# Weaving the two layers of an expert network on TensorE, block by block

### Which function is being tuned?

```python
for r in range(R):                                   # R = 4 rounds, E = 4 experts
    flat = cur.reshape(-1, h)                        # 2048 tokens x 128
    logits = flat @ Wg[r] + bg[r]
    vals, idx = jax.lax.top_k(logits, 2)
    w = jax.nn.softmax(vals, axis=-1)
    cw = jnp.sum(jax.nn.one_hot(idx, E) * w[..., None], axis=1)
    hmid = jax.nn.gelu(jnp.einsum('nh,ehf->enf', flat, W1) + b1[:, None, :])   # 128 -> 512
    y = jnp.einsum('enf,efh->enh', hmid, W2) + b2[:, None, :]                  # 512 -> 128
    cur = cur + jnp.einsum('ne,enh->nh', cw, y).reshape(b, s, h)
...
x = x + jnp.tanh(g_ffn[0]) * _L0_ffn_ref(_layernorm(x), ...)
```

### Which lines change?

TensorE's order of work inside a unit changes. For all units but the first and the last two, one block of `up(u + 1)` (three products) is followed by one block of `down(u)` (three products), four times. The small products of the routing stand in the middle, after two blocks of each. No product is added or taken away; the queues of the other engines are not touched.

```diff
--- before.py
+++ after.py
@@ -1383,12 +1383,12 @@
                 tr(CWT(q), cw[:, 0:n, :, :].rearrange("p i e t -> p (i e t)"),
                    ident[:, :]).then_inc(job_mm if q < 2 else cwT_done, 1)
 
-            def up(u):
+            def up(u, blocks=range(NF)):
 
                 e, i = u % E, u // E
                 c = i % NC
                 pe.wait_ge(x_split, i + 1)
-                for k in range(NF):
+                for k in blocks:
                     w = slice(e * F + k * P, e * F + (k + 1) * P)
                     if u >= 1:
                         pe.wait_ge(gelu_done, NF * (u - 1) + k + 1)
@@ -1396,19 +1396,20 @@
                     mm(ps[:, k, :], w1_hi[:, w], x_lo[:, c, :], start=False, stop=False)
                     mm(ps[:, k, :], w1_lo[:, w], x_hi[:, c, :], start=False, stop=True).then_inc(w1_done, 1)
 
-            def down(u):
+            def down(u, blocks=range(NF)):
                 e = u % E
                 if u >= 2:
                     pe.wait_ge(y_read, u - 1)
                 yb = ps[:, YB + u % 2, :]
-                for k in range(NF):
+                for k in blocks:
                     w = slice((e * NF + k) * D, (e * NF + k + 1) * D)
                     pe.wait_ge(lo_done, NF * u + k + 1)
                     hh, hl = h_hi[:, u % 2, k, :], h_lo[:, u % 2, k, :]
                     mm(yb, w2_hi[:, w], hh, start=k == 0, stop=False)
                     mm(yb, w2_hi[:, w], hl, start=False, stop=False)
                     m = mm(yb, w2_lo[:, w], hh, start=False, stop=k == NF - 1)
-                m.then_inc(y_done, 1)
+                if NF - 1 in blocks:
+                    m.then_inc(y_done, 1)
 
             def down_half(h):
 
@@ -1500,7 +1501,14 @@
             transpose_x(2)
             for u in range(UNITS):
                 i = u // E
-                if u + 1 < UNITS:
+                woven = 1 <= u < UNITS - 2
+                if woven:
+                    for k in range(NF // 2):
+                        up(u + 1, range(k, k + 1))
+                        if u < 2 and k == 0:
+                            moved(pe, last_on[YB + u])
+                        down(u, range(k, k + 1))
+                elif u + 1 < UNITS:
                     up(u + 1)
                 if u == 0:
                     project_o(B - 1)
@@ -1515,9 +1523,13 @@
                     transpose_weights(CWT_AT[u])
                 if u % E == 1 and i > STEPS - NC:
                     transpose_cur(i - 1 - (STEPS - NC))
-                if u < 2:
-                    moved(pe, last_on[YB + u])
-                if u + 1 < UNITS:
+                if woven:
+                    for k in range(NF // 2, NF):
+                        up(u + 1, range(k, k + 1))
+                        down(u, range(k, k + 1))
+                elif u + 1 < UNITS:
+                    if u < 2:
+                        moved(pe, last_on[YB + u])
                     down(u)
             down_half(0)
             down_half(1)
```

### Where does the old version spend its time?

How to read it: one execution, slowest core, us unless ns; L and a number is a source line. 1 busy time by engine, 2 the same in 40 slices (tenths; PEclk the granted TensorE clock), 3 DMA queues, 4 the chain that set the end, 5 groups by cost and what they waited for, 6 DMA issues and landing times.

```text
span 464.9 us, 8783 instructions
## 1 busy us (share of the span) xinstructions
PE 451.3 (97%) x2856; PEld 354.8 (76%) x2856; DVE 366.3 (79%) x729; ACT 360.0 (77%) x742; POOL 70.0 (15%) x109
## 2 busy tenths in 40 slices
PE   8988998899999999999999999999999999999996
PEld 6665766677877788878878887888788878888885
DVE  6987989988888779767876887688768876887776
ACT  5766877497878779877987798779877887787883
POOL 7928966125000000000000000000000000000000
PEclk9999999999999999999999999999999999999999
DMA  6690000050020200400030013002200310023001
GB/s 164 199 191 15 1 6 14 1 183 2 1 91 2 91 2 2 182 1 1 25 159 1 1 49 135 0 1 80 104 0 0 119 66 1 0 69 138 24 0 45
DMA packets 12892, 25.18 MB, mean 54 GB/s; under 512 B 4615, under 2 KB 8496, under 8 KB 10800
## 3 DMA queue, kind: packets, MB, share of 16 engines
q1 hardware_dynamic: 9408, 22.23, 13.7%
q0 software_dynamic: 2784, 2.18, 2.5%
q10 hardware_dynamic: 656, 0.23, 0.2%
HBM read 22.82 MB, written 1.18 MB: 52 GB/s over the span
## 4 chain that ended last, share of the span: by engine, by line
PE 85%; DVE 7%; issue 3%; ACT 2%; POOL 1%; DMA 1%; SPq 0%; DVEq 0%; POOLq 0%; ACTq 0%
PE ps L1408 13%; PE ps L1410 13%; PE ps L1409 13%; PE ps L1395 12%; PE ps L1397 12%; PE ps L1396 12%; PE ps L1275 2%; DVE least L902 2%; PE ps L1261 1%; PE ps L1297 1%; DVE rT_sb L918 1%; PE ps L1303 1%; DMA x_sb<-in_x_dram 1%; PE ps L1362 1%; DVE below L911 1%
## 5 line engine op out<-in xcount | busy, mean ns | idle before, releaser
L953 DVE TENSOR_TENSOR h_lo<-g_sb,h_hi 128x512 fp32r<-128x512 f32 x256 | 170.1, 688 | 76.3 <-ACT h_hi L818 76.3
L811 ACT ACTIVATE g_sb<-ps,cols 128x512 f32<-128x512 f32 x256 | 174.1, 691 | 41.4 <-PE ps L1397 40.8
L818 ACT ACTIVATE h_hi<-g_sb 128x512 fp32r<-128x512 f32 x256 | 155.5, 638 | 0.0
L1408 PE MATMUL ps<-h_hi,w_hi 128*128 128x512 f32 x252 | 102.4, 406 | 0.1
L1395 PE MATMUL ps<-x_hi,w_hi 128*128 128x512 f32 x256 | 101.0, 395 | 0.0
L1397 PE MATMUL ps<-x_hi,w_lo 128*128 128x512 f32 x256 | 100.1, 391 | 0.0
L1396 PE MATMUL ps<-x_lo,w_hi 128*128 128x512 f32 x256 | 99.7, 390 | 0.0
L1410 PE MATMUL ps<-h_hi,w_lo 128*128 128x512 f32 x252 | 99.6, 395 | 0.0
L1409 PE MATMUL ps<-h_lo,w_hi 128*128 128x512 f32 x252 | 99.4, 394 | 0.0
L1408 PEld LDWEIGHTS ps<-h_hi,w_hi 128*128 128x128 f32 x252 | 47.3, 188 | 14.0 <-issue 2.7
L1397 PEld LDWEIGHTS ps<-x_hi,w_lo 128*128 128x128 f32 x256 | 48.0, 188 | 11.4
(11 more groups left out here) (126 smaller groups left out, 374.5 us busy)
## 6 DMA issues: line engine op xcount, KB each, us to landing
cwb_even<-cw_rows SPq DMA_DIRECT2D x8, 1024.0 KB, 5.4
cwb_odd<-cw_rows SPq DMA_DIRECT2D x8, 1024.0 KB, 5.0
w_hi<-in_L_ffn_W_dram POOLq DMA_DIRECT2D x2, 1024.0 KB, 10.8
w_in<-in_L_ffn_W_dram SPq DMA_DIRECT2D x1, 1024.0 KB, 5.5
x_sb<-in_x_dram SPq DMA_DIRECT2D x3, 256.0 KB, 5.4
out_dram<-xn SPq DMA_DIRECT2D x3, 256.0 KB, 2.5
ctxT<-in_ctx_dram SPq DMA_DIRECT2D x3, 115.5 KB, 5.2
v_st<-v_sb SPq DMA_DIRECT2D x14, 19.2 KB
```

Of the source, the lines that this page charges most:

```text
L811: nc.scalar.activation(g_sb[:, k, :], ps[:, k, :], ACT.Gelu_apprx_tanh, bias=b1_c[:, e * NF + k:e * NF + k + 1]).then_inc(gelu_done, 1)
L818: nc.scalar.activation(h_hi[:, u % 2, k, :], g_sb[:, k, :], ACT.Copy).then_inc(hi_done, 1)
L953: nc.vector.tensor_tensor(h_lo[:, u % 2, k, :], g_sb[:, k, :], h_hi[:, u % 2, k, :].bitcast(F32), ALU.subtract).then_inc(lo_done, 1)
L1408: mm(yb, w2_hi[:, w], hh, start=k == 0, stop=False)
```

### How fast was the old version?

| | us |
|---|---|
| time before, median of 3 runs | 466.62 (466.54 to 467.97) |
| the profiled execution's own time | 466.59 |
| its span, first to last instruction | 464.9 |
| TensorE (PE) busy | 451.3 (97%) |
| VectorE (DVE) busy | 366.3 (79%) |
| ScalarE (ACT) busy | 360.0 (77%) |
| granted TensorE clock, mean | 0.999 |

### What did the forecast say?

TensorE was taken to bound the expert part, its product count unchanged; stalls of 1.2 us at six wide routings and perhaps 0.6 us at two narrow ones, about 8.4 us, led to 475.5 us, range 469 to 480.

### Faster or slower?

Change in run time: +2.0%.

| | before | after |
|---|---|---|
| time, median, us | 466.74 (466.54 to 467.97) | 475.68 (475.14 to 477.46) |
| ratio to before | | 1.0198, 95% interval 1.0183 to 1.0214 |
| the profiled execution's own time, us | 466.59 | 475.14 |
| its span, us | 464.9 | 473.4 |
| TensorE busy | 451.3 (97%) | 453.6 (96%) |

The account below looks back on a forecast made before the run.

Parts of the forecast that it names:

- The count of products: TensorE in the expert part: a unit's 24 products run without a gap, 5.56 us per unit; the change takes nothing off.
- The two corrections: First-layer product spacing: 1 to 2.5 us more if the quicker second half is lost, up to 6 us less if spread.
- its rival: All products: the weave brings quicker spacing everywhere and the routing chain costs little, about 462 us; chance of faster 0.07.
- The size of the wait: TensorE at each of six wide routings: stands still about 7.67 - 6.74 + 0.25 us, 1.2 us.
- the distance before: Old order, a unit's last first-layer block to the next unit's first second-layer block: 60 products apart, 13.9 us.
- the narrow routings: TensorE at each of the two narrow routings: stands still perhaps 0.6 us.

### Why was the prediction right?

The prediction, 475.5 us in a range of 469 to 480, held: 475.68 us were measured, 2.0% slower than before (ratio 1.0198, interval 1.0183 to 1.0214).

**The main cause.** At each wide routing (one for two chunks of tokens; six of the eight) TensorE stands still for 1.05 us in the second layer, because the woven order asks for a unit's first split hidden block 30 products after the last first-layer block of the unit before it, where the old order left 48 products between the two. On the way lies a chain that takes 7.67 us in both kernels: VectorE's subtractions and routing steps, the gate's tanh at the head of ScalarE's queue, and only then the next unit's GELU, rounding and subtraction. Before, this chain was hidden; now it is about one microsecond too long. With the weave kept and only the tanh put one unit later in ScalarE's queue, the kernel took 466.55 us (0.9997 of the time before, 0.9987 to 1.0006): with that one place in the queue changed, the whole loss is gone.

**The count of products bounds the rest.** The prediction said that the change takes nothing off TensorE's path, as it keeps the products and their spacing. An ordinary woven unit takes 5.55 us against 5.56 us before. Woven only in the 37 units away from the routings, the kernel took 467.18 us; woven only in the 24 units at them (the unit of each routing's tanh and the two behind it), 475.75 us, the whole loss. The two corrections that the prediction held ready (1 to 2.5 us more if the quicker spacing of some products were lost, up to 6 us less if it spread) did not come about, nor did its rival, a kernel of about 462 us through quicker spacing everywhere.

**The size of the wait.** Forecast were 1.2 us for each of six wide routings: the chain of 7.67 us, less the 6.74 us from the start of the block's GELU to the moment when the second layer wants the result, and 0.25 us for restarting. Eight units with a wide routing take 46.76 us against 45.55 us, 1.21 us more. Each term came out: in the woven trace the GELU starts at 261.40, and without a wait the second layer would have gone on at 268.17, 6.77 us later; the stalled product starts 0.15 us after the subtraction's end, and the next one 0.08 us later than usual. This distance could be counted in the trace before: 30 products of about 0.232 us, less the time in which the block becomes visible to ScalarE.

**A reading that missed: the distance before.** The prediction put 60 products, 13.9 us, between the block at which the chain starts and the second-layer product at which it ends, in the old order. There are 48: in the trace before, the block's last product starts at 300.69 and the product that uses the end of the chain at 312.04, 11.35 us later. The chain began late there, with a GELU at 301.95, 1.26 us behind that product (0.43 us in the woven kernel), and its subtraction ended at 309.62, so there were 2.42 us of slack. The slip did not reach the forecast, because only the 30 products of the woven order enter the sum. The same 2.42 us lead to the wait by another way: the weave takes away 18 products, about 4.2 us, and the GELU starts 0.83 us sooner, which leaves the chain some 0.9 us too long.

**A step that missed: the narrow routings.** Forecast were 0.6 us at each of the two routings for one chunk, at the same place, the second layer's first product. At the first, TensorE's products are 0.40 us apart where 0.23 is usual, so it lost only about 0.2 us there. At the second it lost 0.84 - 0.23 = 0.6 us as forecast, and then about 0.7 us more at a place that the prediction did not name: the transpose of the routing weights, two units behind the gate there and three behind the gate at the wide routings. TensorE comes to it before VectorE, whose queue has the later subtractions first, has made the weights:

```profile
146.68 0.40 PE L1410 MATMUL ps<-h_hi,w_lo 128*128 128x512 f32 x1
147.75 0.28 PE L1383 MATMUL ps<-ident,cw 128*16 128x128 f32 x1 [0.68 <-ACT g_sb L811]
```

```profile
147.51 0.19 DVE L1050 SCALAR_TENSOR_TENSOR cw<-rank,wgt 128x16 f32<-128x16 f32 x1
```

(Timelines of TensorE and VectorE after the change.) The transpose at 147.75 follows the weights that VectorE finishes at 147.70, whatever releaser the line names. The two stretches of TensorE's timeline with the narrow routings are 0.47 and 1.38 us longer than before, 1.85 us together where 1.2 us were forecast, and for partly another reason.

**What of the number was luck.** The terms of the forecast add up to 7.2 + 1.2 = 8.4 us, which on 466.62 us gives 475.0 us; the 475.5 us that it named stand 0.5 us higher, without a term for it. In the two profiled executions the expert part lost 9.02 us, and 0.52 us came back because the attention part happened to end earlier. So the forecast's distance of 0.2 us from the measured median is partly luck; the 1.2 us for each wide routing, which make up most of the loss, are not.

**Why the tanh holds back work that is ready.** In the woven kernel the first-layer block for which the GELU at 266.58 us waits was finished by 262.75 us (its last product started at 262.36 and is shown 0.39 us long), but the tanh stood ahead of it in ScalarE's queue and waited 3.32 us for VectorE. The Trainium skill, page "TensorE: Matmul & The Clock Gate", section "Architectural detail: the array is 16× 32×32, not 1× 128×128", calls the queues of ScalarE and VectorE strict FIFO; the trace agrees, with 3.83 us between the block's end and its GELU.

**What the lost time looked like beforehand.** ScalarE's waits for the routing steps sum to 25.6 us in the expert part in the kernel before and to 25.6 us in the woven one. In the first they cost nothing, in the second about 8 us. The number to read was not the wait but the slack behind it. Once the slack is used up, the chain works one to one: with 0.64 us of routing work added to each wide routing of the woven kernel, eight units took 47.40 us instead of 46.76 us.

### What carries over to other kernels?

Before interleaving two stages more finely, count the instructions between each producer and its consumer, in the old and the new order, and compare that distance with the longest chain between them, not with the usual one: here the usual chain, from a block's GELU to the end of its subtraction, took about 2.5 us (255.85 to 258.38 in the woven trace), and the chain across a routing 7.67 us, for which the woven order left 6.8 us. Where the bounding engine already ran without gaps, as here, the finer order won nothing and only spent slack. An instruction that waits for another engine belongs in an in-order queue as late as its consumers allow: one unit later cost nothing here, and with it the woven order took as long as the old one. The old order with the later tanh was not run.

### What did the runs show of the hardware that was not expected?

The product behind a stalled one started later than usual: 0.31 us after it (269.22 to 269.53, and 0.31 us at each of the other five wide routings) where 0.23 to 0.24 us were the rule. In the profiled execution of the woven kernel the mean granted TensorE clock was 1.000 of full speed, the upper of its two levels (2.4 GHz), in spite of a gap of about one microsecond in every eight units.
